# GpSimd's masked expert inputs start when VectorE's are done, in an eight-core attention and mixture-of-experts kernel

### What does this kernel compute?

```python
x = x + attention(layernorm(x), Wq, Wkv, Wo)
h = layernorm(x)                                         # N x 128
probs = softmax(h @ gate_w.T)                            # N x 8
vals, idx = top_k(probs, 2)
weight = zeros(N, 8).at[arange(N)[:, None], idx].add(vals / vals.sum(-1, keepdims=True))
d1 = einsum('enr,efr->enf', einsum('nd,erd->enr', h, A1), B1) * 2.0
d3 = einsum('enr,efr->enf', einsum('nd,erd->enr', h, A3), B3) * 2.0
act = silu((h @ w_gate.T)[None] + d1) * ((h @ w_up.T)[None] + d3)
out = einsum('ne,enf->nf', weight, act) @ w_down.T
out = out + einsum('ne,enr,edr->nd', weight, einsum('enf,erf->enr', act, A2), B2) * 2.0
x = x + out
```

### Which lines change?

GpSimd's `mask_inputs(a)` no longer waits for `z_ready`, but for the mask (as before) and for `zm_ready`, the count of VectorE's finished products, up to the four of this half. VectorE itself starts its four products only when `z` and the mask are there, so its count covers both. The products, their buffers, their engines and the order of work on every engine stay as they were.

```diff
             def mask_inputs(a):
 
-                pool.wait_ge(z_ready, 2 * a + 2)
                 pool.wait_ge(mask_T_ready, a + 1)
+
+                pool.wait_ge(zm_ready, 4 * (a + 1))
                 for m in range(2):
                     for zm, z in ((zm_hi, z_hi), (zm_lo, z_lo)):
                         pool.tensor_tensor(zm[m][1][:, half(a)], mask_T[:, a, 0, :], z[m][:, :].bitcast(fp32),
```

### What did one profiled run look like?

One profiled execution on the slowest core, in us unless ns is written; L12 is line 12 of the kernel. 1 busy time (PEld: TensorE's weight loads), 2 busy tenths in 40 slices (PEclk: granted clock), 3 DMA queues, 4 the chain that ended last, 5 costly groups with the idle time before them and its releaser, 6 DMA issues.

```text
span 147.1 us, 2813 instructions; the slowest of 8 cores (144.4 to 147.1 us)
## 1 busy us (share of the span) xinstructions
PE 135.2 (92%) x980; PEld 113.2 (77%) x980; DVE 99.5 (68%) x260; ACT 90.8 (62%) x246; POOL 39.9 (27%) x65
## 2 busy tenths in 40 slices
PE   5888498999999999999999999999999999799991
PEld 5775397689797876896697678868789998699880
DVE  0845849587877967849794568656828797669513
ACT  2113788797969779889659778588623761069010
POOL 3304910606044080090129600003702001900000
PEclk9999959999999999999999999999999999999999
DMA  3799300000000000000000000000000000000101
GB/s 114 144 331 248 108 0 4 2 2 0 4 0 0 0 0 4 0 0 0 9 0 0 0 0 0 7 0 0 4 0 0 0 0 4 0 0 0 42 0 38
DMA packets 4879, 3.93 MB, mean 27 GB/s; under 512 B 640, under 2 KB 3968, under 8 KB 4864
## 3 DMA queue, kind: packets, MB, share of 16 engines
q1 hardware_dynamic: 4176, 3.35, 8.3%
q10 hardware_dynamic: 688, 0.39, 1.2%
HBM read 3.48 MB, written 0.26 MB: 25 GB/s over the span
## 4 chain that ended last, share of the span: by engine, by line
PE 74%; DVE 13%; ACT 6%; issue 3%; DMA 2%; POOL 1%; DVEq 0%
PE psum L1060 13%; PE psum L1022 10%; PE psum L999 7%; PE psum L1101 7%; PE psum L1103 6%; PE psum L1102 6%; PE psum L1001 5%; PE psum L1070 4%; PE psum L947 4%; DVE neg_max L490 3%; PE psum L980 3%; PE psum L1043 2%; DMA x<-in_x 2%; ACT probs_T L805 2%; ACT probs L795 2%
## 5 line engine op out<-in xcount | busy, mean ns | idle before, releaser
L795 ACT ACTIVATE probs<-psum,neg_max 128x128 f32<-128x128 f32 (+3 forms) x64 | 33.1, 525 | 11.3 <-DVE neg_max L490 11.3
L490 DVE TENSOR_REDUCE neg_max<-psum 128x2 f32<-128x256 f32 (+3 forms) x32 | 26.3, 823 | 17.7 <-PE psum L1010 12.5
L805 ACT ACTIVATE probs_T<-psum 128x256 f32<-128x256 f32 (+3 forms) x32 | 22.6, 705 | 5.1 <-PE psum L1022 4.9
L999 PE MATMUL psum<-k_hi,q_split 128*128 128x256 f32 (+2 forms) x64 | 23.7, 380 | 2.0 <-DVE q_split L447 1.5
L1022 PE MATMUL psum<-ident,probs 128*128 128x128 f32 x160 | 23.1, 275 | 0.6 <-ACT probs_T L805 0.6
L1060 PE MATMUL psum<-probs_T,v 128*64 128x256 f32 (+1 forms) x192 | 20.8, 352 | 0.0
L1001 PE MATMUL psum<-k_lo,q_split 128*128 128x256 f32 (+2 forms) x64 | 20.5, 330 | 0.0
L1022 PEld LDWEIGHTS psum<-ident,probs 128*128 128x128 f32 x160 | 18.4, 142 | 1.9 <-issue 1.2
L1060 PEld LDWEIGHTS psum<-probs_T,v 128*64 128x64 f32 x192 | 12.4, 136 | 7.3 <-issue 2.7
L999 PEld LDWEIGHTS psum<-k_hi,q_split 128*128 128x128 f32 x64 | 12.6, 197 | 4.8 <-issue 3.5
L297 POOL TENSOR_TENSOR q_rot<-q_cos,q_sin 128x256 f32<-128x256 f32 x6 | 5.0, 840 | 37.7 <-DVE q_sin L437 37.7
(11 more groups left out here) (169 smaller groups left out, 297.3 us busy)
## 6 DMA issues: line engine op xcount, KB each, us to landing
wo<-in_wo SPq DMA_DIRECT2D x1, 512.0 KB, 8.0
wq<-in_wq SPq DMA_DIRECT2D x1, 256.0 KB, 7.1
w_gate<-in_w_gate SPq DMA_DIRECT2D x1, 256.0 KB, 6.2
w_up<-in_w_up SPq DMA_DIRECT2D x1, 256.0 KB, 6.5
b_gate<-in_b_gate SPq DMA_DIRECT2D x1, 256.0 KB, 5.6
b_up<-in_b_up SPq DMA_DIRECT2D x1, 256.0 KB, 6.0
w_down<-in_w_down SPq DMA_DIRECT2D x1, 256.0 KB, 6.5
a_down<-in_a_down SPq DMA_DIRECT2D x1, 256.0 KB, 6.7
```

The source lines that it names most:

```text
L490: nc.vector.tensor_reduce(out=neg_max[:, s, :], in_=scores(n)[:, :, 0:(i + 1) * P], op=ALU.max, axis=AX.X, negate=True).then_inc(max_ready, 1)
L795: nc.scalar.activation(probs[s][:, h, 0:(i + 1) * P], scores(n)[:, h, 0:(i + 1) * P], ACT.Exp, bias=neg_max[:, s, h:h + 1], accum_out=row_ ...
L805: nc.scalar.activation(probs_T[r % 2][:, 2 * p:2 * p + 2, 0:i + 1, l * P:(l + 1) * P], turned(m).rearrange("p h (j q) -> p h j q", q=P), A ...
L999: nc.tensor.matmul(out, q, k_hi[:, 0:seen_keys(i)], start=h == 0 or not together, stop=False, skip_group_check=True)
```

### How fast was the old version?

| what | value |
|---|---|
| median of 3 runs | 148.32 us (148.15 to 148.46) |
| the profiled execution's own time | 148.79 us |
| span of its slowest core (core 3) | 147.1 us; the eight cores 144.4 to 147.1 us |
| mean granted TensorE clock, core 3 | 0.988 of full speed |
| busy, of the span | TensorE 92%, VectorE 68%, ScalarE 62%, GpSimd 27% |
| chain that ended last, by engine | TensorE 74%, VectorE 13%, ScalarE 6%, issue 3%, DMA 2%, GpSimd 1% |

### What happened to the run time?

Faster: a run takes 0.76% less time than it did.

| | before | after |
|---|---|---|
| median | 148.41 us | 147.38 us |
| profiled execution | 148.79 us | 147.14 us |
| span of core 3, the slowest | 147.1 us | 145.4 us |
| VectorE busy, core 3 | 99.5 us | 96.4 us |
| GpSimd busy, core 3 | 39.9 us | 38.5 us |

Both medians are of 22 runs, and they differ by 1.03 us. The ratio is 0.9924 with a 95% interval of 0.9896 to 0.9951, that is 0.7 to 1.5 us faster. In some executions whole cores ran at a granted TensorE clock near 0.82 and took some 15 us longer; every ratio here leaves such executions out, and of such a trace only the other cores are read.

A forecast was written before the change was run, and what follows sets the result against it. The prediction took VectorE's four second-half products, slowed by GpSimd's, to bound the kernel for a moment while TensorE idled. The sum was 148.32 - 1.04 = 147.28 us; it predicted 147.3 us, range 146.9 to 147.9 us.

The forecast's parts named there:

- What bounds the kernel there: Second half, ahead of unit 0 on TensorE: VectorE's four products bind the kernel for a moment; TensorE stands idle 1.04 us.
- Why the products were slow: Second half: GpSimd runs its four products at the same time; a VectorE product takes 0.95 us beside it, 0.43 us almost alone.
- What it misread: Second half's masked products: a VectorE product took 0.43 us where it ran almost alone.
- The size of VectorE's saving: Second half: VectorE's four products need at most 4 x 0.43 = 1.7 us, done near 125.95 us, 1.4 us sooner.
- The size of the gain: TensorE ahead of unit 0, second half: the gain is its idle time, 1.04 us, and should reach the end whole.
- The price: Second half: GpSimd's four take 2.9 us, to about 128.9 us; unit 4 would start at 130.62 us, leaving 1.7 us slack.
- The strongest way to the other side: GpSimd's later products beside VectorE's work take 6 us; unit 4 waits 1.3 us; 148.6 us; slower by over 0.2%: 0.03.
- No effect in the first half: First half: TensorE busy with attention, its unit 0 long after both engines' products; nothing gained or lost.

### Why was the prediction right, and where a term was off?

The change makes GpSimd start its four masked products of a token half only when VectorE's four are done. It made the kernel faster, 147.38 us against 148.41 us, ratio 0.9924 (0.9896 to 0.9951). The prediction was 147.3 us. That the medians differ by 1.03 us, where 1.04 us was forecast, is in part luck: the interval of the ratio is 0.7 to 1.5 us wide, and the term behind the forecast was too small, as told below.

**The main cause** is contention in the second half alone. Beside GpSimd's products, which ran at the same time, three of VectorE's four products took 0.94 to 0.96 us each and began 0.88 us apart; without them each took 0.42 us and they began 0.34 us apart. TensorE's next work needed all four, and it had run out of other work. The idle time of 1.04 us ahead of that work was gone on all eight cores after the change. From the start of the second half's mask copy to the last VectorE instruction the kernel took 21.08 to 21.11 us before and 19.79 to 19.80 us after, and the path ahead of it did not move. With the change in the second half alone the ratio was 0.9898 (0.9855 to 0.9941) and that stretch 19.8 us. With the change in the first half alone the stretch stayed at 21.1 us.

**What bounds the kernel there.** The prediction said that VectorE's products bound it for a moment and TensorE idles. Right: when GpSimd filled tiles with zeros in place of its second-half products, with no wait on VectorE, the stretch was also 19.8 us.

**Why the products were slow.** The prediction put it on GpSimd's work at the same time. Right, and the runs say which part: reads. Beside GpSimd's fills, which only write, VectorE's products took 0.42 us. The two need not read the same tiles: elsewhere in the kernel before, a VectorE product of the same size took 0.94 us when a GpSimd product of other tiles had started 0.06 us ahead of it, and 0.44 us on a core where it started first. When GpSimd started behind VectorE's first product, two products in place of three were slowed, and the stretch shrank by 0.53 us, near the 0.88 - 0.34 = 0.54 us of one product. The Trainium skill, "SBUF — State Buffer", section "Who interferes with whom", states that a VectorE instruction with two SBUF inputs contends with a GpSimd instruction that reads SBUF, and not with one that only writes. The traces agree: 0.95 us beside reads, 0.42 us beside writes. It also states that a VectorE instruction with at most one SBUF input, outside the two-port modes, does not contend. After the change VectorE masked the ranks, with one input in PSUM, in 0.69 us beside GpSimd's 0.74 us, both as fast as alone.

**What it misread.** The prediction took VectorE's first product, 0.43 us, for one that ran almost alone. It did not: GpSimd's first started 0.04 us behind it and ran beside it to its end. It kept its time because it had started first, and GpSimd's took 0.98 us in place of 0.73 us. With GpSimd's two waits swapped, GpSimd was 0.02 us ahead, and VectorE's first product took 0.99 us. The sum is not touched, since a product without GpSimd beside it took 0.42 us after the change. But in such a first pair it is the product that starts second that is slowed, and the prediction did not see that.

**The size of VectorE's saving.** The prediction counted 4 x 0.43 = 1.7 us for the four and 1.4 us saved. In fact such products began every 0.34 us and overlap a little at their ends. The last one ended 3.75 us after the mask copy's start before and 2.13 us after it, 1.62 us sooner. This cost nothing, since the gain was capped by TensorE's idle time anyway.

**The size of the gain.** The prediction took the idle column, 1.04 us, for the gain. This term was too small: in the trace the stretch from the mask copy to the last VectorE instruction shrank by 1.29 us. The column counts from the end of the last matmul, which comes 0.28 us after its start, but in a busy stream the next matmul starts 0.12 us after that start. From start to start the stall was 1.32 us, 1.20 us more than in a busy stream, and the next matmul then came 0.22 us later in place of 0.12 us. Together that is 1.30 us, and it reached the end whole, as the prediction had said of its 1.04 us. The interval of the timed ratio, 0.7 to 1.5 us, holds both sizes, so only the trace tells them apart.

**The price.** The prediction said that GpSimd would finish later but 1.7 us ahead of the first work that needs it. It finished 5.10 us after the mask copy's start, and that work started at 6.85 us: 1.75 us. By the prediction's sums these would have been 5.35 and 7.10 us. Both came 0.25 us sooner, so the slack came out right although its two ends did not. It was real and finite. With GpSimd's second-half products made twice, that work started 1.12 us later and the ratio to before was 0.9985 (0.9959 to 1.0012), so the gain was eaten up.

**The strongest way to the other side**, that GpSimd's later products would be slowed by VectorE's later work, did not come: they took 0.73 to 0.74 us each. VectorE's only instruction beside them was the masking of the ranks, which has one input in PSUM.

**No effect in the first half.** Right: the starts of the two mask copies are 22.57 to 22.61 us apart before and after, although VectorE's four products there ended 1.61 us sooner behind the first copy (at 103.81 + 0.42 us with the copy at 100.70 us, against 105.11 + 0.95 us with the copy at 100.92 us).

### What carries over to other kernels?

When two engines slow each other and one result is needed first, let the engine with the early deadline run alone and the other behind it. The pair as a whole took longer here (from the first product's start to the last one's end 4.4 us in place of 3.6 us), and the kernel was still faster, because GpSimd had 1.75 us to spare; in the other order, with VectorE behind GpSimd, it lost 1.77 us. Ask first whether somebody waits at that spot: the same contention in the first half cost nothing. And read a stall of TensorE from start to start of its matmuls, not from the idle column.

### What did the runs show of the hardware that was not expected?

The order of two waits on GpSimd moved its start by 0.07 us, although the other wait, for `z`, had been met 1.6 us before. With the wait for the mask last, the product started 0.74 to 0.75 us after the mask copy's start; with it first, 0.67 to 0.68 us. That was enough to put it ahead of VectorE, at 0.70 us, and the loser of such a race pays: VectorE's first product took 0.99 us in place of 0.43 us, TensorE's work that needs VectorE's four came 0.55 us later, and the path from the mask copy to the end grew by 0.57 us. Why an already met wait shifts the start stays open.

The two engines do not quite take turns. Alone, VectorE's products began 0.34 us apart and GpSimd's 0.70 us apart, 1.04 us for one of each; together each engine began one every 0.88 us. The Trainium skill, "SBUF — State Buffer", section "SBUF: two separate sides", states that whichever of the two starts first gets their shared ports for the whole instruction and the other fully blocks. The trace agrees as to who is slowed in a first pair, and roughly as to how long. With the waits swapped, VectorE's product, begun at 123.86 us, ended at 124.85 us, 0.28 us behind the end of GpSimd's at 124.57 us. But in the steady state a pair costs 0.16 us less than the sum of the two.

A stall of 2.8 us on TensorE may cost more than itself. With VectorE's products put behind GpSimd's, TensorE stood idle for 2.8 us on all eight cores, and on two of them the granted clock fell, right behind the stall, from 2.4 to 1.2 GHz. That the stall was the cause is not shown by more than this order in time, and why six cores kept their clock stays open. The stretches of core 4, which fell, and of core 0, which did not (us of the stretch, busy us of TensorE, weight loads, VectorE, ScalarE and GpSimd, then the granted clock, DMA share and GB/s):

```profile
124.00:127.00 3.00, 0.60 (x6) 0.39 (x4) 1.50 (x4) 0.00 (x0) 2.08 (x4) 1.00 0.00 0
127.00:129.00 2.00, 1.58 (x8) 1.49 (x9) 0.36 (x2) 0.00 (x0) 0.00 (x0) 0.71 0.00 0
129.00:131.00 2.00, 2.00 (x6) 1.59 (x5) 0.69 (x1) 0.00 (x0) 0.00 (x0) 0.50 0.00 0
131.00:133.00 2.00, 2.00 (x17) 1.92 (x16) 0.75 (x2) 1.36 (x4) 0.00 (x0) 0.93 0.00 0
```

```profile
127.00:129.00 2.00, 0.60 (x5) 0.60 (x6) 1.35 (x4) 0.00 (x0) 0.06 (x1) 1.00 0.00 0
129.00:131.00 2.00, 2.00 (x14) 1.74 (x13) 0.69 (x1) 0.19 (x1) 0.00 (x0) 1.00 0.00 0
```

The first block is core 4, the second core 0. The path from the mask copy to the end was 24.4 us on those two cores and 22.84 to 22.88 us on the other six. Behind the stall of 1.04 us in the kernel before, and of 1.60 us with GpSimd's waits swapped, no core fell: the granted clock from 122 to 136 us was 1.00 on all eight.
